# A four-layer graph network on 512 nodes: tile-wise take-up of x in layers two to four, leaky scores in one step, row marks in the first layer

**Profile.** The page is one execution under the profiler, slowest core; times in us unless marked ns, Lnnn a source line. Parts: engine busy times, 40 slices in busy tenths (PEclk is TensorE's granted clock), DMA queues, the critical chain, the costliest instruction groups (busy, mean ns, idle before and its releaser), DMA issues.

```text
span 169.0 us, 2757 instructions
## 1 busy us (share of the span) xinstructions
PE 126.2 (75%) x978; PEld 87.2 (52%) x978; DVE 114.5 (68%) x335; ACT 62.1 (37%) x134; POOL 61.1 (36%) x117
## 2 busy tenths in 40 slices
PE   1644677999966795879899989888999999990000
PEld 0111436667544764444784649444468789990000
DVE  7779999587405666646626597585457598487982
ACT  3741880991000331335631493184417282000000
POOL 8057777777777770110003000300000373311021
PEclk9999999999999689999999999999999999999555
DMA  6963122212221220000000000000000000000001
GB/s 145 323 171 78 41 54 50 49 47 56 49 53 47 55 54 20 0 0 0 4 0 0 0 0 0 0 0 6 0 4 2 0 4 0 0 4 16 0 2 47
DMA packets 5765, 5.83 MB, mean 35 GB/s; under 512 B 1651, under 2 KB 4470, under 8 KB 5750
## 3 DMA queue, kind: packets, MB, share of 16 engines
q0 software_dynamic: 1280, 2.62, 6.5%
q1 hardware_dynamic: 4470, 3.02, 6.4%
HBM read 5.38 MB, written 0.26 MB: 33 GB/s over the span
## 4 chain that ended last, share of the span: by engine, by line
PE 36%; POOL 21%; DVE 20%; issue 10%; ACT 8%; DMA 2%; POOLq 1%; DVEq 0%; ACTq 0%
POOL by_edge L371 19%; PE bank L1239 5%; PE bank L1509 4%; PE bank L1528 3%; PE bank L1543 3%; PE bank L1440 2%; PE bank L1414 2%; PE bank L1293 2%; ACT A L1131 2%; PE bank L1478 2%; DMA by_edge<-in_L_gnn_edge_table_dram,edge_at 2%; DVE lists L856 2%; DVE weighed L927 2%; POOL rstd L380 2%; ACT arena L1155 1%
## 5 line engine op out<-in xcount | busy, mean ns | idle before, releaser
L371 POOL DMA_INDIRECT by_edge<-in_L_gnn_edge_table_dram,edge_at x40 | 41.7, 1043 | 17.3 <-issue 11.9
L380 POOL TENSOR_TENSOR rstd<-var_eps,half_neg 128x3 f32<-128x3 f32 (+1 forms) x10 | 7.4, 739 | 57.0 <-DVE var_eps L670 39.6
L1239 PE MATMUL bank<-keep,ones 128*128 128x512 f16 x70 | 19.1, 414 | 3.7 <-DVE squares L426 3.7
L394 POOL TENSOR_TENSOR arena<-by_edge,arena 128x512 f32<-128x512 f32 x5 | 8.1, 1633 | 29.4 <-DVE arena L884 27.5
L1293 PE MATMUL bank<-by_edge 128*128 128x128 f32 x80 | 12.3, 297 | 1.7 <-DVE by_edge L487 1.7
L1293 PEld LDWEIGHTS bank<-by_edge 128*128 128x128 f32 x80 | 10.9, 205 | 3.1 <-DVE by_edge L487 2.1
L1239 PEld LDWEIGHTS bank<-keep,ones 128*128 128x128 f16 x70 | 6.7, 103 | 10.2 <-DVE squares L426 3.7
L856 DVE TENSOR_TENSOR lists<-bank,lists 128x512 f32<-128x512 f32 x10 | 6.9, 690 | 6.6 <-ACT lists L1192 6.5
L1509 PE MATMUL bank<-hot_row,early 128*128 128x128 bf16 (+3 forms) x51 | 9.3, 291 | 1.4 <-DVE lists L856 0.8
L480 DVE TENSOR_TENSOR by_edge<-by_edge,bank 128x512 f32<-128x512 f32 x9 | 6.1, 681 | 6.2 <-DMA by_edge<-in_L_gnn_edge_table_dram,edge_at 6.2
L1282 PE MATMUL bank<-early,hot_col 128*128 128x128 bf16 x120 | 9.7, 238 | 0.7 <-DVE by_edge L480 0.4
(11 more groups left out here) (221 smaller groups left out, 277.8 us busy)
## 6 DMA issues: line engine op xcount, KB each, us to landing
A<-in_adj_dram SPq DMA_DIRECT2D x4, 256.0 KB, 3.5
by_edge<-in_L_gnn_edge_table_dram,edge_at POOLq DMA_INDIRECT x40, 2.8
x<-in_x_dram SPq DMA_DIRECT2D x1, 256.0 KB, 5.6
early<-in_x_t_dram SPq DMA_DIRECT2D x1, 256.0 KB, 4.3
out_dram<-u SPq DMA_DIRECT2D x4, 64.0 KB, 1.6
early<-in_L_gnn_w_hh_dram SPq DMA_DIRECT2D x1, 192.0 KB, 4.4
early<-in_L_gnn_w_ih_dram SPq DMA_DIRECT2D x1, 192.0 KB, 5.3
w<-in_L_gnn_W_dram SPq DMA_DIRECT2D x2, 64.0 KB
```

The source lines that it names most:

```text
L371: G.indirect_dma_start(out=t_edge[:, k, c, :], out_offset=None, in_=edge_table, in_offset=bass.IndirectOffsetOnAxis(ap=edge_at[:, k, c:c + ...
L380: G.tensor_tensor(rstd[:, a:b], var_eps[:, a:b], half_neg[:, a:b], ALU.pow).then_inc(S("rstd_ready"), 1)
L394: G.tensor_tensor(rows[:, :, :, 0:D], t_edge[:, k, :, :].rearrange("p c (h d) -> p c h d", d=D), rows[:, :, :, D:D + 1].broadcast_to([P, C ...
L1239: MM(bank[:, b, :], ones16[:, :], keep16[:, :], start=True, stop=True)
```

**Timings so far.**

- median of 3 runs: 171.4 us (171.2 to 171.52)
- profiled execution: 171.28 us, span 169.0 us
- TensorE matmul (PE) busy: 126.2 us, 75%
- TensorE weight load (PEld) busy: 87.2 us, 52%
- VectorE (DVE) busy: 114.5 us, 68%
- ScalarE (ACT) busy: 62.1 us, 37%
- GpSimd (POOL) busy: 61.1 us, 36%
- chain that ended last: PE 36%, POOL 21%, DVE 20%, issue 10%, ACT 8%
- layer one: to about 72 us
- layer two: about 73 to 90 us
- layer three: about 92 to 106 us
- layer four: from about 108 us

**Task.**

```python
def reference(x, adj, ...):                      # x [512, 128], adj [512, 512] of 0 and 1, a few per cent of it set
    # layer 1: gated unit over edge features
    agg = einsum('ij,jh,ijh->ih', adj, x, edge_table.reshape(512, 512, 128))
    r, z from sigmoid(agg @ w_ih.T + b_ih + x @ w_hh.T + b_hh); nn = tanh(in_ + r * hn)
    x = layernorm(x + (1 - z) * nn + z * x)
    # layer 2: attention and a two-layer perceptron
    att = softmax((x @ Wq) @ (x @ Wk).T - (1 - (adj > 0)) * 1e6)
    x = layernorm(x + relu(relu(att @ (x @ Wv) @ W1 + b1) @ W2 + b2))
    # layer 3: additive scores
    Wh = x @ W
    e = (Wh @ a1)[:, None] + (Wh @ a2)[None, :]
    e = where(e >= 0, e, 0.2 * e)
    x = layernorm(x + softmax(where(adj > 0, e, -9e15)) @ Wh)
    # layer 4: four heads, a leaky pair per edge
    pair = leaky(Wl(x)[:, None] + Wr(x)[None, :], 0.2)
    alpha = softmax(where(adj != 0, einsum('ijhd,d->ijh', pair, a), -1e9), axis=1)
    x = layernorm(x + relu(layernorm(einsum('ijh,jhd->ihd', alpha, Wv(x))) * ln_g + ln_b))
    return x
```

**Change tried.**

- `transpose_x`, the copies to `xt` and what reads them go by groups of x tiles: (0, 1), (2) and (3). The norms of layers two and three give the tiles in the same groups, each with its own power on GpSimd.
- Layer two: queries and values of tiles 0 to 2 in one piece, those of tile 3 in another; score tiles in column pieces 0:384 and 384:512 (tile 3 in one). The bias of the second layer of the perceptron is written as soon as the mask has read the bank. ScalarE's copies and exponentials have another order.
- Layer three: the attention weights are stored with the factors (ALPHA - 1) and -1. ScalarE copies ALPHA times the row scores once (`low`); VectorE's first operation of each tile reads the row scores from PSUM, adds the column score and takes the minimum with `low`. The four ScalarE writes of `leak` and the copy `s1n` are gone.
- Layer four: projection and the split into parts go by the groups.
- Row marks are made, copied and turned into `cut` inside layer one; `hidden_gates(3)` stands later.
- Filler matmuls: 9 become 3, and runs of 3, 8, 12 and 12 go; 10 become 9.

The diff, with blank lines, small hunks and most unchanged lines left out:

```diff
...
+        AGG, ROWS, XROWS, SMALL, GATES, MARKS = 0, (1, 2), (3, 4), 5, (6, 7, 1, 2), (2, 5)
...
+        X_T = (None, (3, 7, 3), (2, 3, 2), (3, 0, 3))
+        S1, S2, WH, OUT2 = 3, 5, 1, (4, 6, 7, 2)
+        s1 = bank[:, S1, 0:T]
         PROJ = (4, 5, 6, 7)
...
             return then
+        X_GROUPS = ((0, 2), (2, 3), (3, 4))
...
             pool.wait_ge(S("constants_ready"), 1)
-            for n in (1, 3, 5):
-                norm_power(n, 0, T - 1)
-                norm_power(n + 1, T - 1, T)
+            norm_power(1, 0, T - 1)
+            norm_power(2, T - 1, T)
+            for layer in range(2):
+                for n, (a, b) in enumerate(X_GROUPS):
+                    norm_power(3 + len(X_GROUPS) * layer + n, a, b)
             def weigh_rows(k):
...
+                norm_power(9 + n, a, b)
...
                                        agg_gen[:, t * P:(t + 1) * P], ALU.mult, ALU.add).then_inc(S("agg_taken"), 1)
+            def cuts(m):
+                dve.wait_ge(S("ends_ready"), 1)
+                dve.wait_ge(S("marked"), m + 1)
+                link(V.tensor_tensor(cut[:, m, 1:N], row_mark[:, m, 1:N], row_mark[:, m, 0:N - 1], ALU.not_equal))
+                V.tensor_scalar(cut[:, m, 1:N], cut[:, m, 1:N], FAR, None, ALU.mult).then_inc(S("cut_ready"), 1)
...
                     positions(3)
+                if k == 6:
+                    marks()
                 if k == 7:
...
             take_sums(1)
-            marks()
             candidate(1)
...
             last_products(0)
+            cuts(0)
             take_sums(2)
...
-            dve.wait_ge(S("ends_ready"), 1)
-            def cuts(m):
-                dve.wait_ge(S("marked"), m + 1)
-                link(V.tensor_tensor(cut[:, m, 1:N], row_mark[:, m, 1:N], row_mark[:, m, 0:N - 1], ALU.not_equal))
-                V.tensor_scalar(cut[:, m, 1:N], cut[:, m, 1:N], FAR, None, ALU.mult).then_inc(S("cut_ready"), 1)
-            cuts(0)
+            cuts(1)
             dve.wait_ge(S("pen_ready"), 2 * T)
...
-            for t in range(T):
-                residual1(t)
-                tile_stats(2, t)
-                if t == T - 2:
-                    variance(2, 0, T - 1)
-            variance(2, T - 1, T)
-            normalise(xs[2], 3, 0, T - 1)
-            normalise(xs[2], 4, T - 1, T)
-            dve.wait_ge(S("s1_done"), 1)
-            V.tensor_scalar(s1n[:, :], bank[:, 6, 0:T], -1.0, None, ALU.mult).then_inc(S("s1_copied"), 1)
-            cuts(1)
+            def norm_of_layer(n, residual):
+                first = 3 + len(X_GROUPS) * (n - 2)
+                for t in range(2):
+                    residual(t)
+                    tile_stats(n, t)
+                variance(n, 0, 2)
+                residual(2)
+                tile_stats(n, 2)
+                normalise(xs[n], first, 0, 2)
+                variance(n, 2, 3)
+                residual(3)
+                tile_stats(n, 3)
+                variance(n, 3, 4)
+                normalise(xs[n], first + 1, 2, 3)
+                normalise(xs[n], first + 2, 3, 4)
+            norm_of_layer(2, residual1)
             def mask2(t):
-                dve.wait_ge(S("e2_sum"), t + 1)
-                link(V.scalar_tensor_tensor(leak[:, t, :], leak[:, t, :], ALPHA, leak[:, t, :], ALU.mult, ALU.min))
+                dve.wait_ge(S("low_ready"), 2)
+                dve.wait_ge(S("s1_done"), T)
+                link(V.scalar_tensor_tensor(leak[:, t, :], bank[:, S2, :], s1[:, t:t + 1], low[:, :], ALU.add, ALU.min))
                 V.tensor_tensor_reduce(out=att[:, t, :], in0=leak[:, t, :], in1=pen2[:, t, :], scale=1.0,
...
                 dve.wait_ge(S("l2_out"), t + 1)
-                V.scalar_tensor_tensor(u[:, t, :], bank[:, 4 + t, 0:H], rinv[:, t:t + 1], xs[2][:, t, :], ALU.mult,
+                V.scalar_tensor_tensor(u[:, t, :], bank[:, OUT2[t], 0:H], rinv[:, t:t + 1], xs[2][:, t, :], ALU.mult,
                                        ALU.add).then_inc(S("u_ready"), 1)
...
             copy_att(2, 2)
-            for t in range(T):
-                residual2(t)
-                tile_stats(3, t)
-                if t == T - 2:
-                    variance(3, 0, T - 1)
-            variance(3, T - 1, T)
-            normalise(xs[3], 5, 0, T - 1)
-            normalise(xs[3], 6, T - 1, T)
+            norm_of_layer(3, residual2)
             def remainder(t):
...
             Sc.copy(w_v1[:, :], bank[:, GATES[1], 256:256 + H])
-            Sc.copy(wa[:, :], bank[:, GATES[1], 384:386]).then_inc(S("weights_ready"), 1)
+            Sc.mul(wa[:, 0:1], bank[:, GATES[1], 384:385], ALPHA - 1.0)
+            Sc.mul(wa[:, 1:2], bank[:, GATES[1], 385:386], -1.0).then_inc(S("weights_ready"), 1)
             act.wait_ge(S("weights_ready"), 1)
...
                 penalty2(t)
-            for t in range(2, T):
-                gate_tanh(t)
-                cand_tanh(t)
-            act.wait_ge(S("rows_marked"), 1)
             for m in range(2):
+                act.wait_ge(S("rows_marked"), m + 1)
                 Sc.copy(row_mark[:, m, :], bank[:, MARKS[m], :]).then_inc(S("marked"), 1)
+            def take_xt(n, g):
+                a, b = X_GROUPS[g]
+                act.wait_ge(S("xt_done"), len(X_GROUPS) * (n - 1) + g + 1)
+                Sc.copy(xt[:, a * P:b * P], bank[:, X_T[n][g], a * P:b * P]).then_inc(S("xt_ready"), 1)
+            gate_tanh(2)
+            cand_tanh(2)
+            gate_tanh(3)
+            take_xt(1, 0)
+            take_xt(1, 1)
+            cand_tanh(3)
             act.wait_ge(S("control_ready"), 1)
             hard = act.value_load(ctl[0:1, 0:1], min_val=0, max_val=1)
-            def take_xt(n):
-                for m, b in enumerate((3, 2)):
-                    act.wait_ge(S("xt_done"), 2 * (n - 1) + (m + 1))
-                    Sc.copy(xt[:, m * N // 2:(m + 1) * N // 2], bank[:, b, 0:N // 2]).then_inc(S("xt_ready"), 1)
             def copy_att(layer, t):
...
                         bank[:, t % 2, :].rearrange("p (a b) -> p a b", a=T)).then_inc(S(f"att_t_a{layer}"), 1)
-            take_xt(1)
-            act.wait_ge(S("q_done"), 1)
-            Sc.mul(qt[:, :], bank[:, 0, :], -1.0).then_inc(S("q_copied"), 1)
-            act.wait_ge(S("v_done"), 1)
-            Sc.copy(vv[:, :, :], bank[:, 1, :].rearrange("p (t h) -> p t h", t=T)).then_inc(S("v_copied"), 1)
+            def take_q(n, a, b):
+                act.wait_ge(S("q_done"), n)
+                Sc.mul(qt[:, a * P:b * P], bank[:, 0, a * P:b * P], -1.0).then_inc(S("q_copied"), 1)
+            def take_rows(name, n, a, b):
+                act.wait_ge(S(f"{name}_done"), n)
+                Sc.copy(vv[:, a:b, :], bank[:, 1, a * H:b * H].rearrange("p (t h) -> p t h", t=b - a)).then_inc(
+                    S(f"{name}_copied"), 1)
+            take_q(1, 0, 3)
+            take_rows("v", 1, 0, 3)
+            take_xt(1, 2)
+            take_q(2, 3, 4)
+            take_rows("v", 2, 3, 4)
             def exp_att(layer, t):
...
             exp_att(1, 1)
+            copy_att(1, 0)
             exp_att(1, 2)
-            copy_att(1, 0)
+            copy_att(1, 1)
             exp_att(1, 3)
-            copy_att(1, 1)
             hidden(0)
+            hidden(1)
             copy_att(1, 3)
-            for t in range(1, T):
-                hidden(t)
-            take_xt(2)
-            act.wait_ge(S("s1_copied"), 1)
-            act.wait_ge(S("s2_done"), 1)
-            for t in range(T):
-                Sc.activation(leak[:, t, :], bank[:, 5, :], ACT.Identity, bias=s1n[:, t:t + 1],
-                              scale=-1.0).then_inc(S("e2_sum"), 1)
-            act.wait_ge(S("wh_done"), 1)
-            Sc.copy(vv[:, :, :], bank[:, 1, :].rearrange("p (t h) -> p t h", t=T)).then_inc(S("wh_copied"), 1)
+            hidden(2)
+            hidden(3)
+            def take_low(n, a, b):
+                act.wait_ge(S("s2_done"), n)
+                Sc.mul(low[:, a * P:b * P], bank[:, S2, a * P:b * P], ALPHA).then_inc(S("low_ready"), 1)
+            take_xt(2, 0)
+            take_xt(2, 1)
+            take_low(2, 0, 3)
+            take_rows("wh", 2, 0, 3)
+            take_xt(2, 2)
+            take_low(3, 3, 4)
+            take_rows("wh", 3, 3, 4)
             exp_att(2, 0)
+            copy_att(2, 0)
             exp_att(2, 1)
-            copy_att(2, 0)
             copy_att(2, 1)
...
             copy_att(2, 3)
-            take_xt(3)
-            for t in range(T + 1):
-                if t < T:
-                    act.wait_ge(S("proj_done"), t + 1)
-                    Sc.copy(pieces[:, 0, t, :], bank[:, PROJ[t], 0:3 * H]).then_inc(S("part0"), 1)
-                if t >= 1:
-                    act.wait_ge(S("rest_ready"), t)
-                    Sc.copy(pieces[:, 1, t - 1, :], rest[:, t - 1, :]).then_inc(S("part1"), 1)
+            def first_part(t):
+                act.wait_ge(S("proj_done"), t + 1)
```

(179 more changed lines are left out.)

**Predicted.** The prediction took engines waiting for one another, about 57 to 115 us, as the bound. Savings 2.3 + 1.8 + 3.0 + 0.3 + 1.3 less 0.6 made 8.1 us, giving 163.4 us, range 161.2 to 166.6.

**Outcome.** Run time went down by 1.0%.

The changed kernel took 0.9896 of the time of the one before (95% interval 0.9862 to 0.993), about 169.6 us against 171.4 us: faster by 1.8 us, or 1%, where 8.0 us had been forecast. The profiled execution took 169.77 us, with a span of 167.6 us.

A forecast was written before the change was run, and what follows sets the result against it.

The forecast's parts named there:

- the transposes and partial products would keep TensorE's clock up: Layers two to four: they fill the same gaps as the 42 filler matmuls taken out, so no fall of the clock.
- layer three would lose nothing: Layer three, first exponential to last product: VectorE's 1.4 us per tile paces it; little more comes, a gain of 0.3 us.
- the 3.0 us between layers two and three: Before layer three's first exponential: ScalarE's 2.42 us of score tiles vanish, VectorE reads PSUM; about 3.0 us go.
- a fall over all of layers two to four: Rival: roughly 20 us of chain matmuls take twice as long, half hidden by waits; about 173 us; held unlikely, slower 0.04.
- The fall in layer one of the kernel before: Precedent for the clock's fall: to 0.50 at 58 us, after a stretch with 1.32 of 4 us busy.
- VectorE's two operations, 1.4 us a tile, as the pace: Layer three: VectorE's 1.4 us per tile paces the layer, so only 0.3 us more is gained there.
- 0.3 us for the norm: Norms of layers two and three: a third power per norm on GpSimd gives some 0.3 us back each time.
- a forecast 4.1 us: Start to last product of layer two: 2.3 us from tiles going ahead early and 1.8 us from the busy tail.
- 2.3 us had been counted: Layer two, up to the first mask: three tiles go ahead during the norm, only 128-column pieces follow; saves about 2.3 us.
- instead of 1.8 us: Layer two's busy tail: four bias products, about 1.6 us of TensorE, leave it; 1.8 us counted with the earlier copies.
- no change: Layer one: the marks and their cuts, 1.1 us on VectorE, fit into waits and cost nothing.
- 1.0 us was forecast for it: Layer four: two tiles projected early save 1.3 us; the third power in the norm gives some 0.3 us back.

**Why the prediction was right in direction and wrong in size.**

Forecast were 163.4 us, between 161.2 and 166.6 us; measured were 169.6 us, a gain of 1.8 us instead of 8. Two steps failed: that the transposes and partial products would keep TensorE's clock up, and that layer three would lose nothing. One term, the 3.0 us between layers two and three, was far too large. The largest single part that the runs measured is the fall of the clock, 2.3 us.

**The main cause: TensorE's clock.** The prediction held a fall of the clock unlikely, "as transposes and partial products fill the same gaps". They do not. Before the change, 12 filler matmuls kept TensorE busy all through the norm between layers two and three (2.00 of 2 us from 89 to 91 us), at clock 1.00. The changed kernel drops them and leaves TensorE 0.99 us of work between 86 and 88 us; its clock stands at 0.50 from 90 to 96 us. At half clock the row scores and values of the last tiles took longer, so that the first mask came at 93.30 us, and the nine fillers in front of layer three's first transpose took 3.34 us and held it back to 97.14 us, 1.5 us after the exponential that it reads had ended. With eleven fillers put into those waits the clock stayed at 1.00, the first mask came at 92.19 us and the first transpose at 94.68 us, layer four began 2.3 us earlier, and the kernel took 167.57 us, 0.9773 of before instead of 0.9896. The converse holds too: with only those 12 fillers left out, the kernel before became slower by 1.9 us (ratio 1.0114), with its clock at 0.50 from 93 to 99 us; 1.6 us of its profile's 2.3 us lie behind that point. The prediction had put 173 us to a fall over all of layers two to four; the fall that came covered some 6 us. The fall in layer one of the kernel before, which it named as its measure and put at 58 us, had begun earlier: from 56 to 58 us the granted clock was 0.65, with TensorE busy for 1.98 of 2 us. A fall there is not bound to come: with only TensorE's order in layer three changed, and the same instructions up to there, the profiled execution kept clock 1.00 from 89 to 97 us.

**Layer three's pace.** The prediction took VectorE's two operations, 1.4 us a tile, as the pace and expected 0.3 us of gain. It did not read the new lists of TensorE and ScalarE there. The change runs transpose, copy and product of one tile after the other, 2.27 us a tile, where before the next transpose filled the time of the copy, and it puts ScalarE's copy of one tile ahead of the next tile's exponential. From the first exponential of layer three to its last product it took 7.49 us before and 11.51 us after; 10.34 us with the clock kept up, 8.83 us with TensorE's order put back too, and 8.14 us with ScalarE's as well. Less of that reaches the end, as VectorE then waits in the norm: measured up to the first leaky pair (VectorE's first operation on pairs in layer four), the two orders together cost 1.2 us (17.43 against 16.27 us).

**From layer two to three.** Forecast were 3.0 us less 0.3 us for the norm; with the clock kept up, 0.8 us came (8.42 to 7.62 us between the last product and the first exponential). ScalarE's 2.42 us of score tiles did vanish, but they had not all been a loss. In the trace of the kernel before, VectorE began the first mask behind the first of the four score tiles and worked beside the other three (start us, us, engine, line, op):

```profile
95.93 0.69 DVE L743 SCALAR_TENSOR_TENSOR arena<-arena 128x512 f32<-128x512 f32 x1 [0.52 <-ACT arena L1155]
...
97.28 0.08 DVE L744 DVE_READ_ACCUMULATOR2_ANT negmax<- 128x1 f32 x1
```

Its minimum was ready at 97.36 us, 0.6 us before the exponential started. So from the row scores to the first exponential the time fell only from 2.84 us (95.13 to 97.97) to 1.86 us (91.86 to 93.72), and about 1.0 us is what the vanished writes gave. Another 0.4 us came from the early tiles: from x of the last tile to the row scores it took 2.84 us (from 89.02 us) instead of 3.24 us (from 91.89 us). The norm took 0.6 us back: from the last product of layer two to the last tile of x it took 2.92 us instead of 2.34 us, with three powers on GpSimd in a row and VectorE waiting for the first of them ahead of the last residual; 0.3 us had been allowed. The early tiles gave so little because each of three groups goes through transpose, copy, scores and ScalarE's copies before the next is taken: with the clock kept up, x of the last tile is ready at 89.02 us and copied only at 91.30 us. Transposing and copying the last two tiles together gave 0.4 us back.

**Layer two.** 3.35 us came of a forecast 4.1 us. Taking up three tiles early did what was said: the first mask came 2.1 us earlier, where 2.3 us had been counted. From there to the last product 1.2 us were saved instead of 1.8 us. 0.4 us of the shortfall was already lost in layer one, where "no change" was wrong: the third tile's sum is taken at 63.44 instead of 63.01 us, with VectorE's first cut (0.68 and 0.43 us) right ahead of it and TensorE's own sums 0.2 to 0.3 us later; how it splits between the two was not tried.

**Layer four.** 1.0 us was forecast for it and 2.3 us measured, but about half of that is layer three's: with the order of TensorE put back, the last product came 1.4 us earlier and this stretch grew by 1.05 us. Taken together, from the first exponential of layer three to the first leaky pair, the forecast was 1.3 us of gain; with the clock kept up and both orders put back it took 16.27 us against 16.87 us before, a gain of 0.6 us.

The sum: of 6.7 us that were missing in the profiled span up to layer four, 2.3 us were the clock, 1.2 us the two orders in layer three, 0.4 us the hand-over by single tiles, 0.75 us layers one and two. The rest, some 2 us, is forecast that no run gave back: about 1.5 us between layers two and three, 0.3 us of it the norm, and 0.6 us in layers three and four. For that rest the waits are read from the traces only; a norm with its operations in another order was not tried.

**What to carry to other kernels.**

Before fillers are taken out, ask what TensorE does in every microsecond that they covered; here transposes and partial products did not fill a stretch whose length was set by a norm on two other engines. Work given out in smaller pieces is lost again where an engine's list puts the wait for one piece ahead of work on another that is ready: go through every list around the cut, also that of the engine that isn't the pace. Before the time of an operation that goes is counted as gained, look for what runs beside it: 2.42 us of ScalarE's work went here, and 1.0 us was gained. And a filler ahead of work on the path costs only what it takes beyond the wait that it fills: nine took 2.1 us at full clock and were over before the exponential, and 3.55 us mostly at half clock, when the transpose began 1.5 us after the exponential had ended.

**What the runs showed of the hardware.**

The same instructions at the same times were granted different clocks. The changed kernel and the kernel with TensorE's order in layer three put back issue the same instructions up to the first transpose of layer three, and from 64 to 89.8 us at times that differ by about 0.03 us; the first was granted half the clock from 90 to 96 us, the second the full clock from 89 to 97 us and half of it from 99 to 101 us. The second had also stood at 0.50 from 58 to 60 us, where the first had 1.00. One profile of such a kernel therefore shows one of several courses, and stretches are best compared where the clock is the same. The four executions of the second lay up to 5.3 us apart (167.57 to 172.87 us, at mean clocks of 0.940 and 0.905). The kernel with fillers in the waits had its four executions within 0.8 us; with the same fillers and the order of TensorE put back they lay within 1.9 us, and with ScalarE's put back too, six lay up to 3.9 us apart. So fillers in this one place do not keep the time steady by themselves.
